# Macaron block on one core: a different order of steps in the expert stage's software pipeline

### What does this kernel compute?

```python
x = x + 0.5 * ffn(layernorm(x))        # ffn: layernorm, softmax attention, layernorm, mixture of experts
x = x + linear_attention(layernorm(x)) # elu(q)+1, elu(k)+1, cumulative sums
x = x + 0.5 * ffn(layernorm(x))        # same weights again
# x: 16 x 256 x 128, fp32. The mixture: 8 experts, 2 of them for each token, hidden size 256
weight = sum(one_hot(topk_idx) * softmax(topk_scores))
h = silu(x @ w1[e]) * (x @ w2[e])      # for each expert e
out = sum over e of weight[e] * (h @ w3[e])
```

### Which lines change?

TensorE, ScalarE and VectorE go through the same steps with the same operands in another order. With t the number of the pass:

| engine | before | after |
|---|---|---|
| TensorE | expert(t+1), up(t+1), turn(t+3), down(t-1) | expert(t), turn(t+1), up(t), down(t-2) |
| ScalarE | high(t+2), y_read(t-2), silu(t+1), hid_high(t) | high(t+1), silu(t), y_read(t-2), hid_high(t) |
| VectorE | full(t+2), hid_low(t-1), x_low(t+2), product(t), address(t) | full(t+1), x_low(t+1), product(t), hid_low(t-1), address(t) |

```diff
@@ TensorE, experts
-                def expert(t):
-                    return pe.value_load(tab_e[0:1, t:t + 1], min_val=0, max_val=E - 1)
-
                 turn(0)
-                turn(1)
                 e_of = [None] * NTI
-                e_of[0] = expert(0)
-                up(0, e_of[0])
-                turn(2)
                 for t in range(NTI):
+                    e_of[t] = pe.value_load(tab_e[0:1, t:t + 1], min_val=0, max_val=E - 1)
                     if t + 1 < NTI:
-                        e_of[t + 1] = expert(t + 1)
-                        up(t + 1, e_of[t + 1])
-                    if t + 3 < NTI:
-                        turn(t + 3)
-                    if t:
-                        down(t - 1, e_of[t - 1])
-                        e_of[t - 1] = None
-                down(NTI - 1, e_of[NTI - 1])
+                        turn(t + 1)
+                    up(t, e_of[t])
+                    if t >= 2:
+                        down(t - 2, e_of[t - 2])
+                        e_of[t - 2] = None
+                for t in (NTI - 2, NTI - 1):
+                    down(t, e_of[t])
@@ ScalarE, experts
                 high(0)
-                high(1)
-                silu(0)
                 for t in range(NTI):
-                    if t + 2 < NTI:
-                        high(t + 2)
+                    if t + 1 < NTI:
+                        high(t + 1)
+                    silu(t)
                     if t >= 2:
                         y_read(t - 2)
-                    if t + 1 < NTI:
-                        silu(t + 1)
                     hid_high(t)
@@ VectorE, experts
-                for t in range(2):
-                    full(t)
-                    x_low(t)
+                full(0)
+                x_low(0)
                 for t in range(NTI):
-                    if t + 2 < NTI:
-                        full(t + 2)
+                    if t + 1 < NTI:
+                        full(t + 1)
+                        x_low(t + 1)
+                    product(t)
                     if t:
                         hid_low(t - 1)
-                    if t + 2 < NTI:
-                        x_low(t + 2)
-                    product(t)
                     address(t)
```

### What did one profiled run look like?

How to read it: one execution, slowest core, us unless ns; L and a number is a source line. 1 busy time by engine, 2 the same in 40 slices (tenths; PEclk the granted TensorE clock), 3 DMA queues, 4 the chain that set the end, 5 groups by cost and what they waited for, 6 DMA issues and landing times.

```text
span 1234.0 us, 33806 instructions
## 1 busy us (share of the span) xinstructions
PE 973.9 (79%) x11644; PEld 741.4 (60%) x11644; DVE 997.6 (81%) x2199; ACT 803.6 (65%) x1282; POOL 608.2 (49%) x862
## 2 busy tenths in 40 slices
PE   2799999999837995667798876899999999559970
PEld 2567776777626774445455555577777777447760
DVE  6689999999967996765677875799999999669976
ACT  2669888888835664555555545688888888636650
POOL 4302677777683776210032330016777667737770
PEclk9999999999968998676878888999999999869995
DMA  3673343234313332343212104411111111023326
GB/s 107 204 241 113 113 120 113 79 113 131 103 33 81 105 105 84 109 129 98 61 54 63 59 19 130 128 37 45 38 49 50 47 39 31 25 68 105 106 72 209
DMA packets 146340, 111.58 MB, mean 90 GB/s; under 512 B 15664, under 2 KB 140848, under 8 KB 146224
## 3 DMA queue, kind: packets, MB, share of 16 engines
q1 hardware_dynamic: 124080, 78.70, 22.6%
q0 software_dynamic: 9088, 18.76, 4.7%
q10 hardware_dynamic: 13056, 12.59, 2.9%
HBM read 43.49 MB, written 59.82 MB: 84 GB/s over the span
## 4 chain that ended last, share of the span: by engine, by line
PE 45%; ACT 18%; issue 12%; DVE 11%; POOL 9%; DMA 3%; ACTq 2%; SPq 0%; POOLq 0%; DVEq 0%
PE banks L610 7%; PE banks L468 5%; PE banks L475 5%; POOL ys L1597 4%; PE bank_pv L516 4%; ACT p_hi L796 3%; PE banks L453 3%; PE banks L472 3%; ACT pf L779 3%; DVE x_all L1057 2%; PE banks L449 2%; ACT n L831 2%; ACT xn L723 2%; PE banks L488 2%; PE banks L491 2%
## 5 line engine op out<-in xcount | busy, mean ns | idle before, releaser
L779 ACT ACTIVATE pf<-banks 128x1536 f32<-128x1536 f32 x128 | 185.7, 1451 | 73.2 <-PE banks L475 65.1
L1111 DVE TENSOR_TENSOR p_lo<-pf,p_hi 128x1536 f16<-128x1536 f32 x128 | 223.4, 1745 | 10.1 <-ACT p_hi L796 8.4
L1529 POOL DMA_INDIRECT xs<-n_all,slot x128 | 173.5, 1356 | 54.7 <-issue 38.2
L1597 POOL DMA_INDIRECT ys<-y_out,dest x156 | 153.1, 981 | 81.5 <-ACT y_out L940 53.4
L796 ACT CAST p_hi<-pf 128x1536 f16<-128x1536 f32 x128 | 188.7, 1474 | 2.0
L475 PEld LDWEIGHTS banks<-ident,negm 128*128 128x128 f16 x1536 | 118.1, 97 | 77.5 <-issue 0.8
L1094 DVE TENSOR_REDUCE negm<-banks 128x4 f16<-128x1024 f32 x128 | 153.8, 1201 | 6.4 <-PE banks L453 6.1
L468 PE MATMUL banks<-qst,kst 96*128 96x512 f16 x384 | 146.8, 382 | 3.4 <-ACT pf L779 3.4
L475 PE MATMUL banks<-ident,negm 128*128 128x128 f16 x1536 | 148.3, 219 | 0.0
L610 PE MATMUL banks<-p_hi,w 128*128 128x256 f16 x624 | 119.8, 280 | 16.8 <-issue 14.0
L453 PE MATMUL banks<-kst,qst 96*128 96x128 f16 x1536 | 128.2, 219 | 0.0
(11 more groups left out here) (217 smaller groups left out, 2535.3 us busy)
## 6 DMA issues: line engine op xcount, KB each, us to landing
xs<-zeros SPq DMA_DIRECT2D x128, 130.0 KB
qk_d<-p_hi ACTq DMA_DIRECT2D x48, 256.0 KB, 2.1
x_nats<-xs SPq DMA_DIRECT2D x78, 130.0 KB, 2.2
qst<-qk_d SPq DMA_DIRECT2D x192, 48.0 KB
kst<-qk_d SPq DMA_DIRECT2D x48, 192.0 KB
pf<-ys SPq DMA_DIRECT2D x32, 256.0 KB, 3.0
v_hl<-v_all SPq DMA_DIRECT2D x48, 136.0 KB
qk_d<-p_lo SPq DMA_DIRECT2D x96, 64.0 KB, 1.7
```

The lines of the kernel that those rows point to most:

```text
L779: nc.scalar.activation(pf[:, g % 2, :, :, :].rearrange(flat), banks_t[:, :, :].rearrange("p a b -> p (a b)"), ACT.Exp, scale=HD ** -0.5).t ...
L1111: nc.vector.tensor_tensor(lo, pf[:, g % 2, :, :, :].rearrange(flat), hi, ALU.subtract)\
L1529: nc.gpsimd.indirect_dma_start(xs, bass.IndirectOffsetOnAxis(ap=slot[:, T * b + t, k:k + 1], axis=0), n2_all[:, T * b + t, :], None).then_ ...
L1597: nc.gpsimd.indirect_dma_start(ys, bass.IndirectOffsetOnAxis(ap=dest[:, t % YB, h:h + 1], axis=0), y_out[:, t % YB, h, :], None).then_inc( ...
```

### What were the times without the change?

| | |
|---|---|
| time, median of 3 | 1235.77 us (1233.63 to 1236.08) |
| profiled execution: time, span | 1235.77 us, 1234.0 us |
| busy share of the span | PE 79%, DVE 81%, ACT 65%, POOL 49% |
| first turn of the first stage, last start of a turn in the second | 375.3 us, 1188.9 us |
| stretch 400 to 480 us: Silus (one for each tile) | 31 |
| same stretch: GpSimd's scatter, mean; its longest wait with cause "issue" | 980 ns; 0.3 us |
| same stretch: `x_low` (L1407), mean | 418 ns |
| same stretch: `hid_high` (L947), `y_read` (L940), mean | 609 ns, 369 ns |
| chain that ended last, 429.73 to 437.37 us | PE's matmuls, with 0.17 to 0.25 us of "issue" ahead of each `up` |

### Did it help?

Change in run time: +2.8%.

| | before | after |
|---|---|---|
| time, median | 1234.70 us (1232.96 to 1236.08, 4 runs) | 1268.75 us (1265.70 to 1273.05, 4 runs) |
| ratio, 95% interval | | 1.0279 (1.0245 to 1.0314), slower |
| span of the profiled execution | 1234.0 us | 1266.4 us |
| first to last Silu, stage 1 and stage 2 (38 steps each) | 97.3 and 98.1 us | 114.9 and 114.9 us |
| first turn to last start of `y_read`, stage 1 and stage 2 | 107.4 and 108.2 us | 124.0 and 124.1 us |

What follows compares the result with a forecast made beforehand. The prediction took a closed loop of ScalarE's and VectorE's steps to bound the expert stages: (3.1 - 2.58) x 39 tiles x 2 stages = 40 us more, giving 1276 us, 8 in 10 between 1261 and 1292.

Steps and rivals of the forecast that it cites:

- a ring of ScalarE and VectorE sets the pace: Expert stages: full, high, silu, product, hid_low and address wait on each other in a closed loop, 3.1 us a tile.
- TensorE doesn't set the pace: Expert stages: TensorE needs 2.4 us a tile plus the register load, less than 3.1, and waits.
- The size of the ring: One turn of ScalarE's and VectorE's steps: lengths of 3.29 us, less 0.25 for overlaps, plus 0.1 for hand-overs: 3.1 us.
- start and end of a stage stay alike: First and last tiles of each expert stage: about the same time as before the change.
- the 0.25 us of register load gives nothing back: TensorE ahead of up: 0.25 us of issue leaves the chain, without any gain in time.
- GpSimd fits: GpSimd in the expert stages: its two scatters, 2.6 us, fit into the new time of a tile.
- the clock may fall: TensorE in the expert stages: sparser work could lose clock for a while and cost more; no size given.
- The rival, that the ring has slack because `up` ends early, and GpSimd keeps the pace at 2.56 us: Expert stages: ScalarE runs ahead, GpSimd's scatters set the floor, giving 1234 us; the same 0.03, faster 0.02.

### Why was the prediction right, and where its sum was too large?

**The main cause.** The change makes each of 78 tiles slower because VectorE's and ScalarE's steps form a closed ring: `full`, `high`, `silu`, `product`, `hid_low`, `address`, and the next `full`. VectorE now stands and waits while ScalarE makes `high`, a time that `hid_low` filled before, and ScalarE starts the Silu only behind `high`. In the trace after the change the starts follow each other with 0.58 + 0.31 + 0.63 + 0.61 + 0.60 + 0.33 = 3.06 us a tile, against 80/31 = 2.58 us before. Two runs show it. In the changed kernel, with `hid_low` alone put back between `full` and `x_low`, the time was 1232.5 us (ratio to before 0.9987, 0.9970 to 1.0005), against 1268.8 us with the change. With `address` alone moved into that same place, the ring shortened from 3.06 to 2.72 us, by the 0.33 us that `address` took in it, and the time was 1241.2 us.

**That a ring of ScalarE and VectorE sets the pace: right.** VectorE now waits 0.47 us a tile for `high`, where `hid_low` filled the time before, and the Silu waits for nothing but its turn on ScalarE behind `high`.

**That TensorE doesn't set the pace: right, though its busy share says otherwise.** Its matmuls are recorded busy for 27.40 of 30 us after the change (27.72 before). With 4 of the 12 matmuls of `up` left out, that fell to 23.79 us and the time stayed where it was, 1270.3 us (ratio to before 1.0298, 1.0269 to 1.0326). The weight loads had shown it: 19.97 of 30 us against 23.99 before. The Trainium skill, Perfetto Trace Analysis, Identifying the Most-Contended Engine, says that the matmul busy share is no good measure of how close TensorE is to its limit and advises, beside another measure, the busy share of the weight loads; this trace agrees. The same section says to optimize the engine with the highest occupancy first. With TensorE judged by its weight loads that is VectorE here (24.25 of 30 us), which is in the ring, but less work on it wasn't what was needed: with `hid_low` put back VectorE did the same work for each tile, and the kernel was as fast as before. The share points to an engine, and the ring to the step that has to move; here the measurement decides.

**The size of the ring: 3.1 us forecast, 3.06 measured: right within 0.04 us.** The forecast took the lengths of the steps (3.29 us), took off 0.25 us for overlapping records and added 0.1 us for hand-overs. In the timeline the overlaps come to 0.30 us (the largest is ScalarE's, which starts the Silu 0.31 us behind the start of a `high` of 0.41 us), and the hand-overs are 0.03 us from `full` to `high` and 0.04 us from the Silu to `product`: 3.29 - 0.30 + 0.07 = 3.06 us. At 3.06 us the sum is 0.48 x 78 = 37 us.

**That start and end of a stage stay alike: wrong by about 5 us.** The last tile has no `full` and no `high` of a next tile ahead of its Silu, which followed the one before it by 2.21 us and not by 3.05. From first to last Silu the stages grew by 17.5 and 16.8 us, 34.3 in both, and not by 38 x 0.48 x 2 = 36 us. And from the last Silu to the start of the last `y_read` it is 4.1 us in place of 5.0 in each stage, since before the change the Silu ran a tile ahead of the rest. From the first turn to the first Silu nothing changed (5.1 us). So the two stages grew by 32.5 us, and the span by 32.4. The forecast of 40 us for both stages was 8 us more, 3 us by the size of the ring and 5 us by start and end. The medians of the times differ by 34 us, and 1268.8 us lies below the forecast of 1276 us, within its range of 1261 to 1292.

**That the 0.25 us of register load gives nothing back, that GpSimd fits, that the clock may fall.** The first two were right: TensorE's idle 0.18 to 0.24 us stands ahead of each turn now, off the chain, and GpSimd waits for `y_read` for 22.5 of 80 us. The clock didn't fall: it is 1.00 in all stretches from 390 to 500 us and from 1120 to 1230 us.

**The rival, that the ring has slack because `up` ends early, and GpSimd keeps the pace at 2.56 us: refuted** by the 3.06 us of ring that the timeline shows without slack. `up` did end early (its last matmul starts at 431.93, the Silu at 433.08), but ScalarE couldn't use it: it stood ahead of `high` and waited 0.77 us a tile for `full`.

**What the prediction didn't see: other rings lie right below the one it found.** It treated the hunks of ScalarE and VectorE as the cause and TensorE's as harmless. TensorE's hunk alone, on the kernel before, took 1263.1 us (ratio 1.0226, 1.0200 to 1.0251), by what I read as a ring of turn, full, hid_low and down of 2.96 us. The neighbours `full` and `x_low` alone, with the look ahead of two tiles kept, took 1266.7 us (1.0250, 1.0228 to 1.0272), by a ring over two tiles of 3.02 us each. And with the Silu moved ahead of `high` in the changed kernel it still was 1267.9 us (1.0264, 1.0235 to 1.0293), by a ring of up, silu, high and x_low of 3.01 us. TensorE's hunk cost 29 us alone and the neighbours 32 us, together more than the 34 us of the whole change, which fits a pace that is that of the longest ring and not the sum of them. The rings of these last three runs are read from their timelines and not shown: none was opened in a run of its own.

### What carries over to other kernels?

When engines work through their steps in order, list for a new order every closed path that leads from a step back to the same step of the next tile, over data and over the order on each engine, and add up starts to starts, not lengths; the longest one is the pace, whatever the busy shares say. Put work of another tile (here `hid_low`) into the time in which an engine waits for its partner: moving that one step took the kernel from 1268.8 to 1232.5 us, while the shorter look ahead that it kept cost nothing. A look ahead is set by all engines together: TensorE's new order was free where VectorE and ScalarE had the changed order too, with `hid_low` put back, and cost 2.3% where they kept the old one, with VectorE two tiles ahead.

### What did the runs show of the hardware?

`down`, 12 matmuls, took mostly 0.67 us (0.67 to 0.80) in the chain of the kernel before and of the one with `hid_low` put back, where it mostly didn't have to wait for `hid_low`. It took mostly 0.99 us (0.98 to 1.14) with TensorE's part of the change alone, and 1.06 us in the changed kernel (432.14 to 433.20 us), where it starts 0.20 us behind the end of `hid_low`; its first matmuls then start further apart. So TensorE's matmuls are recorded busy for 27.40/30 x 3.06 = 2.79 us a tile after the change, against 27.72/30 x 2.58 = 2.38 us before, for the same work. Why the matmuls behind a wait start slowly wasn't tried.

The records of neighbouring operations on one engine overlap: a `product` of 0.69 us is followed by the start of `hid_low` after 0.61 us, and a `high` of 0.41 us by the start of the Silu after 0.31 us. A sum of lengths is therefore longer than the time that the steps take.
